# Recommender tower: lookups of 256 samples, one group ahead, with the products split in half banks

**Profile.** How to read it: one execution, slowest core, us unless ns; L and a number is a source line. 1 busy time by engine, 2 the same in 40 slices (tenths; PEclk the granted TensorE clock), 3 DMA queues, 4 the chain that set the end, 5 groups by cost and what they waited for, 6 DMA issues and landing times.

```text
span 414.0 us, 12674 instructions
## 1 busy us (share of the span) xinstructions
PE 358.6 (87%) x5504; PEld 285.4 (69%) x5504; DVE 218.5 (53%) x775; ACT 151.6 (37%) x259; POOL 271.3 (66%) x264
## 2 busy tenths in 40 slices
PE   0988877587959999947999999996999999997888
PEld 0766666466748888735787888784787888784766
DVE  4999983230518895330366889240376885330420
ACT  2454343014253434433223333553223343462222
POOL 4888887777777777777777777777777777100000
PEclk9999998959978999997999999998899999998999
DMA  8999384212172333252264333252264312020020
GB/s 196 249 238 244 90 230 111 53 53 57 48 218 75 119 100 80 56 136 56 55 160 115 103 106 99 54 137 61 54 167 116 100 46 52 22 85 3 5 70 0
DMA packets 21122, 41.58 MB, mean 100 GB/s; under 512 B 5866, under 2 KB 7538, under 8 KB 21068
## 3 DMA queue, kind: packets, MB, share of 16 engines
q1 hardware_dynamic: 12732, 23.72, 21.1%
q0 software_dynamic: 8192, 16.79, 16.2%
q10 hardware_dynamic: 144, 0.26, 0.5%
HBM read 40.75 MB, written 0.01 MB: 98 GB/s over the span
## 4 chain that ended last, share of the span: by engine, by line
PE 51%; POOL 34%; issue 12%; DMA 2%; ACT 1%
POOL rows L270 34%; PE lookup_ps L288 19%; PE gram_ps L315 8%; PE tower_ps L346 7%; PE tower_ps L354 5%; PE rows_ps L299 4%; PE tower_ps L344 3%; PE tower_ps L361 1%; DMA index<-in_ids_cols 1%; PE tower_ps L330 1%; PE rows_ps L465 1%; PE lookup_ps L458 1%; PE tower_ps L458 1%; DMA rows<-in_tbl,index 1%; ACT work L529 0%
## 5 line engine op out<-in xcount | busy, mean ns | idle before, releaser
L270 POOL DMA_INDIRECT rows<-in_tbl,index x256 | 270.4, 1056 | 82.0 <-issue 77.4
L665 DVE TENSOR_SCALAR one_hot<-ids_all,row_number 125x512 fp32r<-125x512 int32 x344 | 151.8, 496 | 24.4 <-PE lookup_ps L288 19.3
L288 PE MATMUL lookup_ps<-one_hot,part_hi 125*128 125x512 f32 x344 | 140.4, 408 | 16.9 <-DVE part_lo L653 10.3
L288 PE MATMUL lookup_ps<-one_hot,part_lo 125*128 125x512 f32 x344 | 136.1, 396 | 0.8 <-issue 0.8
L676 DVE STREAM_TRANSPOSE work<-work 128x32 f32<-128x32 f32 x416 | 54.3, 193 | 150.2 <-ACT work L511 149.6
L288 PEld LDWEIGHTS lookup_ps<-one_hot,part_hi 125*128 125x128 f32 x344 | 65.8, 191 | 33.0 <-issue 17.8
L486 ACT COPY features<-lookup_ps 128x512 f32<-128x512 f32 x40 | 46.6, 1172 | 102.1 <-PE lookup_ps L288 102.1
L288 PEld LDWEIGHTS lookup_ps<-one_hot,part_lo 125*128 125x128 f32 x344 | 65.8, 191 | 14.0 <-issue 1.2
L315 PE MATMUL gram_ps<-features 128*26 128x26 f32 x4096 | 52.8, 194 | 19.0 <-issue 12.7
L315 PEld LDWEIGHTS gram_ps<-features 128*26 128x26 f32 x4096 | 44.4, 105 | 32.1 <-issue 24.5
L346 PE MATMUL tower_ps<-work,w1z 105*128 105x256 f32 (+1 forms) x168 | 45.6, 411 | 0.0
(11 more groups left out here) (50 smaller groups left out, 115.6 us busy)
## 6 DMA issues: line engine op xcount, KB each, us to landing
ids_all<-in_ids_rows SPq DMA_DIRECT2D x39, 256.0 KB
rows<-in_tbl,index POOLq DMA_INDIRECT x256, 3.5
w1z<-in_w SPq DMA_DIRECT2D x8, 252.0 KB
w1z<-in_w SPq DMA_DIRECT2D x8, 240.0 KB
rows<-in_tbl SPq DMA_DIRECT2D x4, 448.0 KB
w1z<-in_w SPq DMA_DIRECT2D x8, 210.0 KB
work<-in_tbl SPq DMA_DIRECT2D x2, 560.0 KB
dense_t<-in_dense_cols SPq DMA_DIRECT2D x8, 128.0 KB, 2.6
```

What stands on the lines that cost most here:

```text
L270: nc.gpsimd.indirect_dma_start(rows[:, k % RING, i, :], None, tables[GATHERED[n]], bass.IndirectOffsetOnAxis(ap=index[:, tile * NG + n:til ...
L288: mm = nc.tensor.matmul(lookup_ps[k % 2][:], part[:, c, :], one_hot[:, i % SLOTS, :], start=(c == 0 and part is part_hi[u]), stop=(c == sl ...
L665: nc.vector.tensor_scalar(one_hot[:, i % SLOTS, :], ids_all[0:ROWS, k % IDS_RING, :], row_number[0:ROWS, int(slices[u] != min(slices)), pa ...
```

**Old kernel.**

| what | value |
|---|---|
| median of 3 runs | 416.33 us (416.06 to 420.6) |
| profiled execution, its own time | 416.11 us |
| its span in the profile | 414.0 us |
| TensorE (PE) matmuls | 358.6 us, 87% of the span |
| GpSimd (POOL) | 271.3 us, 66% |
| VectorE (DVE) | 218.5 us, 53% |
| ScalarE (ACT) | 151.6 us, 37% |
| mean granted clock of TensorE | 0.955 of full speed |
| shares of the chain that ended last | PE 51%, POOL 34%, issue 12%, DMA 2%, ACT 1% |

**Computes.**

```python
e = jnp.stack([tbl_0[ids[:, 0]], ..., tbl_25[ids[:, 25]]], axis=1)      # 2048 x 26 x 128
combined = jnp.concatenate([dense[:, None, :], e], axis=1)              # 2048 x 27 x 128
interactions = jnp.einsum('bnd,bmd->bnm', combined, combined)
z = jnp.concatenate([dense, interactions[:, TRIU_I, TRIU_J]], axis=1)   # 128 + 351
h = jnp.concatenate([z, dense], axis=1)                                 # 607
h = jnp.maximum(h @ W_top1 + b_top1, 0.0)                               # 512
h = jnp.maximum(h @ W_top2 + b_top2, 0.0)                               # 256
y = h @ W_top3
```

**Modification.** The first wide keeps its lookups of 512 samples. From group 2 on, lookups, 0/1 matrices, ids and the copies of the looked-up rows go by groups of 256 samples, so that the six groups have 516 slices of 256 columns in place of 258 of 512. Two tables share a PSUM bank, and the rings hold 16 matrices and 8 id rows of half the size. While group g is worked on, the lookups of group g + 1 write the other half of the feature rows. The products of a bank are issued in two halves of 64 matmuls, and the order on all engines is new: in each group lookups alternate with row turns, half banks and tower steps of the job before.

```diff
-SLOTS = 8
+SLOTS = 16
+IDS_RING = 8
 AHEAD = 3
-EARLY = 2
+EARLY = 4
...
-        ids_all = sb("ids_all", [P, IDS_RING, WIDE], I32)
-        one_hot = sb("one_hot", [ROWS, SLOTS, WIDE], F32R)
+        ids_all = sb("ids_all", [P, IDS_RING, GROUP], I32)
+        one_hot = sb("one_hot", [ROWS, SLOTS, GROUP], F32R)
...
+        def table_at(group, u):
+            return u if group < 2 else (group - 1) * NO + u
+
+        def slice_at(group, u, c):
+            return first_slice[u] + c if group < 2 else (group - 1) * NSLICES + first_slice[u] + c
+
...
+        def lookup_columns(k):
+
+            if k < NO:
+                return lookup_ps[k % 2][:]
+            return lookup_ps[k % 2][:, k // 2 % 2 * GROUP:(k // 2 % 2 + 1) * GROUP]

...
+            for group in range(1, GROUPS):
+                if group < LAST:
+                    for u in range(EARLY if group == 1 else 0, NO):
+                        load_ids(table_at(group + 1, u))
+                        if u == 1 and group >= 2:
+                            store_y(group - 2)
+                if group >= 2:
+                    load_dense(group)
+                load_w1z(group)
+            for job in range(GROUPS - 3, GROUPS):
...
-            def lookup(wide, u):
-                k = wide * NO + u
-                if wide == 0:
+            def lookup(group, u):
+                k = table_at(group, u)
+                if group == 0:
                     pe.wait_ge(hi_ready, u + 1)
                     pe.wait_ge(lo_ready, u + 1)
-                if k >= 2:
+                if group == 2 and u < EARLY:
+                    pe.wait_ge(lookup_copied, NO)
+                elif k >= 2:
                     pe.wait_ge(lookup_copied, k - 1)
                 for c in range(slices[u]):
-                    i = wide * NSLICES + first_slice[u] + c
+                    i = slice_at(group, u, c)
                     pe.wait_ge(one_hot_ready, i + 1)
                     for part in (part_hi[u], part_lo[u]):
-                        mm = nc.tensor.matmul(lookup_ps[k % 2][:], part[:, c, :], one_hot[:, i % SLOTS, :],
+                        mm = nc.tensor.matmul(lookup_columns(k), part[:, c, :], one_hot_of(i),
                                               start=(c == 0 and part is part_hi[u]),
                                               stop=(c == slices[u] - 1 and part is part_lo[u]))
                     mm.then_inc(one_hot_used, 1)
...
-            def gram(tile, r):
-                if r == 0:
+            def gram(tile, r, half):
+                if r == 0 and half == 0:
                     pe.wait_ge(rows_copied, (tile + 1) * TGROUPS)
                     pe.wait_ge(dense_copied, tile + 1)
-                    if tile % 4 == 0:
-                        pe.wait_ge(lookup_copied, (tile // 4 + 1) * NO)
-                if tile == 0:
+                    if tile % 2 == 0:
+                        pe.wait_ge(lookup_copied, table_at(tile // 2, NO - 1) + 1)
+                if half == 0 and tile == 0:
                     pe.wait_ge(gram_cleared, r + 1)
-                else:
+                elif half == 0:
                     pe.wait_ge(gram_copied, 2 * tile + r - 1)
-                for w in range(BANK_QUADS):
+                for w in range(half * BANK_QUADS // 2, (half + 1) * BANK_QUADS // 2):
                     for j in range(4):
-                        c, at = tile % 2 * TILE + j * BLOCK + r * BANK_QUADS + w, tile % 4 // 2 * SIDES
+                        c, at = tile % 2 * TILE + j * BLOCK + r * BANK_QUADS + w, tile // 2 % 2 * SIDES
                         mm = nc.tensor.matmul(gram_ps[r][j * BLOCK:j * BLOCK + SIDE, w * SIDE:(w + 1) * SIDE],
                                               features[:, c, at:at + SIDE], features[:, c, at + 1:at + NODES],
                                               start=True, stop=True)
-                mm.then_inc(gram_done, 1)
+                if half == 1:
+                    mm.then_inc(gram_done, 1)

...
+            gram(0, 0, 0)
+            turn_rows(1, 0)
+            turn_rows(1, 1)
+            gram(0, 0, 1)
+            lookup(2, 0)
+            gram(0, 1, 0)
+            turn_rows(1, 2)
+            turn_rows(1, 3)
+            gram(0, 1, 1)
+            lookup(2, 1)
+            gram(1, 0, 0)
+            lookup(2, 2)
+            gram(1, 0, 1)
+            gram(1, 1, 0)
+            lookup(2, 3)
+            gram(1, 1, 1)
+
+            for group in range(1, LAST):
+                even, odd, job = 2 * group, 2 * group + 1, group - 1
+
+                def ahead(u):
+                    if not (group == 1 and u < EARLY):
+                        lookup(group + 1, u)
+
+                ahead(0)
+                turn_rows(even, 0)
+                turn_rows(even, 1)
+                ahead(1)
+                turn_rows(even, 2)
+                turn_rows(even, 3)
+                ahead(2)
+                for n in range(ZSLICES):
+                    pairs(n, job)
+                ahead(3)
+                gram(even, 0, 0)
+                layer1(0, job)
+                gram(even, 0, 1)
+                ahead(4)
+                gram(even, 1, 0)
+                layer1(1, job)
+                gram(even, 1, 1)
+                ahead(5)
+                turn_rows(odd, 0)
+                turn_rows(odd, 1)
+                layer1(2, job)
+                turn_rows(odd, 2)
+                turn_rows(odd, 3)
+                ahead(6)
+                gram(odd, 0, 0)
+                layer1(3, job)
+                gram(odd, 0, 1)
+                ahead(7)
+                gram(odd, 1, 0)
+                layer2(0, job)
+                gram(odd, 1, 1)
+                layer2(1, job)
+                ahead(8)
+                layer3(job)
+                ahead(9)
+
+            even, odd, job = 2 * LAST, 2 * LAST + 1, LAST - 1
+            for n in range(ZSLICES):
+                pairs(n, job)
+            turn_rows(even, 0)
+            turn_rows(even, 1)
+            layer1(0, job)
+            turn_rows(even, 2)
+            turn_rows(even, 3)
+            layer1(1, job)
+            gram(even, 0, 0)
+            layer1(2, job)
+            gram(even, 0, 1)
+            gram(even, 1, 0)
+            layer1(3, job)
+            gram(even, 1, 1)
+            turn_rows(odd, 0)
+            turn_rows(odd, 1)
+            layer2(0, job)
+            turn_rows(odd, 2)
+            turn_rows(odd, 3)
+            gram(odd, 0, 0)
+            layer2(1, job)
+            gram(odd, 0, 1)
+            gram(odd, 1, 0)
+            layer3(job)
+            gram(odd, 1, 1)
...
+                if group == 0:
+                    out = bass.AP(features, SIDES - NO + u, [[GROUP * WIDTH, P], [NODES, 2], [WIDTH, GROUP]])
+                    nc.scalar.copy(out, lookup_columns(k).rearrange("p (h s) -> p h s", h=2)).then_inc(lookup_copied, 1)
+                else:
+                    nc.scalar.copy(features[:, :, group % 2 * NODES + SIDES - NO + u], lookup_columns(k)).then_inc(lookup_copied, 1)
...
+            def make_table(group, u):
+                for c in range(slices[u]):
+                    make_one_hot(group, u, c)
+
+            make_table(2, 0)
+            make_table(2, 1)
+            make_table(2, 2)
             turn_products(0)
+            make_table(2, 3)
+            make_table(2, 4)
             turn_products(1)
+            make_table(2, 5)
+            for group in range(1, LAST):
+                if group > 1:
+                    for u in range(2, 6):
+                        make_table(group + 1, u)
+                make_table(group + 1, 6)
+                turn_products(2 * group)
+                for u in range(7, NO):
+                    make_table(group + 1, u)
+                turn_products(2 * group + 1)
+                if group < LAST - 1:
+                    make_table(group + 2, 0)
+                    make_table(group + 2, 1)
+            turn_products(2 * LAST)
+            turn_products(2 * LAST + 1)
```

More of the change, by code:

```diff
@@ L21 @@
 WIDE = 2 * GROUP
-WIDES = B // WIDE
 RING = 12
-IDS_RING = 4
 BLOCK = 32
@@ L69, in step_at, with build @@
     return job * NSTEPS + STEPS[kind] + n
-def build(nc, dense_cols, ids_rows, ids_cols, tables, w1, w2, vectors, y):
+def build(nc, dense_cols, ids_wide, ids_rows, ids_cols, tables, w1, w2, vectors, y):
     slices = [tables[f].shape[0] // ROWS for f in ONE_HOT]
@@ L169, in build, with ids_place, ids_holder, slice_place @@
         NSLICES = first_slice[NO]
+        def ids_place(k):
+            return 2 * k if k < NO else k + NO
+        def ids_holder(place):
+            return place // 2 if place < 2 * NO else place - NO
+        def slice_place(i):
+            return 2 * i if i < NSLICES else i + NSLICES
+        def slice_holder(place):
+            return place // 2 if place < 2 * NSLICES else place - NSLICES
+        def table_at(group, u):
+            return u if group < 2 else (group - 1) * NO + u
+        def slice_at(group, u, c):
```

(161 more changed lines are left out.)

61 lines of the change are left out of this document (removed).

**Forecast.** TensorE sets the time from about 187 us, gathers bounding only the first half. Group 1 ends at 118 us, groups 2 to 6 at 47 each reach 353; 27, 19 and 2 more give 401 us, range 387 to 415.

**After the run.** Faster: a run takes 4.5% less time than it did.

The changed kernel takes 396.3 us (median of 4 runs, 395.46 to 397.52) against 416.19 us before: a ratio of 0.9547, 95% interval 0.9486 to 0.9609, or 19.9 us less.

What follows compares the result with a forecast made beforehand.

Steps and rivals of the forecast that it cites:

- The cause named: Whole kernel: no arithmetic removed; TensorE gets lookups where it waited, and the last group's lookups move ahead.
- Gathers set the first half: First half: a gather every 1.25 us, 40 us to a group; TensorE needs about 45, so gathers bound only there.
- Groups 0 and 1: Start: group 0's lookups end at 60.7 us, its products with four lookups at about 80, group 1 at 118.
- Groups 2 to 6: Middle groups: 47 us each, from half a wide, 46.2, less some 2 of idle and clock, plus 2.5 for lookups.
- the price of narrow lookups: Groups 2 to 6: half-width lookups add 2.5 us to each group, taken as a bound.
- the bound of row turns: Narrow lookups: at most the 0.128 us of a 128-column row turn with its weight load, against 0.115 at half width.
- the rival, weight loads that don't hide: Narrow lookups: 0.145 us each, 31 us over 1032, eating the gain; time near 420 us; no chance of its own given.
- A wait of 1 to 2 us at a group's start: Group start: VectorE's matrices follow the product turns, so TensorE may wait 1 to 2 us.
- VectorE's matrices: Matrices at 256 columns: about 0.27 us each, estimated from 496 ns at 512, against 0.23 to 0.26 for TensorE's pair.
- The end: After groups 2 to 6, at 353 us, only products and tower are left: 27 us, then 19, for 399 of span.
- Group 7's term: Last group: without lookups it takes 27 us.

**Why the prediction was right, and where its steps missed.**

The time was forecast at 401 us, with 387 to 415 as its range, and came out at 396.3, 0.9547 of before (0.9486 to 0.9609). The cause named was the right one: TensorE got lookups to do where it had waited for gathers, copies and VectorE.

**The main cause: work moved into the gather-bound first half.** At 214.5 us the changed kernel has done the products of tiles 0 to 7, the towers of groups 0 to 2 (jobs 0 to 2) and the lookups of groups 0 to 4. The kernel before had then done the same products, but of the third wide's 39.3 us of lookups only one table, 3.7 us, and it still lacked 4.4 us of job 2's last layers. Half of 39.3 is group 4's share, so the lead is 19.7 - 3.7 + 4.4 = 20.4 us of TensorE's work, at the pace of the kernel before. Most of it is idle time put to use: 17.0 us less of it between 60 and 210.7 us. From there to the end before took 199.6 us and after takes 181.0, 18.6 less: all of the gain, and some 2 us more, was made by 214.5 us. With the lookups of groups 2 to 4 alone put back into their own groups the kernel took 414.2 us, against 392.75 with the same load order and lookups ahead: 21 us lost, TensorE waiting 13.3 us for gathers, and the idle time and clock of the first half back at their old values. That run ended job 2 at 216.7 us without any of group 4's lookups; with lookups ahead job 2 and those lookups, 20.6 us of work, were done by 214.9. Executions of the two kernels at the same mean clock, 0.983, took 409.57 and 413.02 us without and 396.86 us with lookups ahead, so the clock alone isn't the cause.

**Gathers set the first half: right.** Before, the chain followed GpSimd until 184.6 us; TensorE waited for tile 7's rows until 187.06. When 30 unused matmuls kept TensorE busy through an earlier wait of the kernel before, its clock between 80 and 100 us went from 0.74 to 1.00 and it still waited for the same rows until 188.25 us. A higher clock ahead of a gather didn't bring its rows sooner; work that doesn't need the gather helps.

**Groups 0 and 1: right to 80 us, then 6 short.** Group 0's products with four lookups were forecast to end at 80 us and ended at 80.6. Group 1 was forecast to end at 118 us, and its lookups ended at 124. Its 38 us are about a later group's 47 less four lookups, with no term for waits or clock of its own; the window from 80 to 100 us shows a clock of 0.83 and 3.5 us idle. The clock is at half (0.50) from 85.0 to 91.7 us, 0.8 us behind a wait of 2.5 us for ScalarE's copies. The Trainium skill (TensorE: Matmul & The Clock Gate, "HAM oscillation — how this bites in real kernels") says that waits between bursts of matmuls bring the lower clock. The trace fits that.

**Groups 2 to 6: put at 47 us each, measured 45.1, 45.0, 45.1, 46.3 and 47.2.** The term mis-sized is the price of narrow lookups, 2.5 us a group by the bound of row turns (0.128 us each, against 0.115 for half of a 512-column lookup; over the 172 lookups of a group that is 2.2, not 2.5). The trace has 16 lookups of 256 columns in 1.90 us against 3.69 for 512, or 0.119 us against half of 0.231; the narrow form alone in the old order cost 5.3 us over six groups, 0.9 a group. So the rival, weight loads that don't hide and make it 0.145 us to a lookup, is out. The bound itself was loose: row turns of 128 columns go at 0.87 us for 8, 0.109 each, once they don't wait. The trace of the kernel before has this pace too (start us, duration us):

```profile
230.50 0.44 PE rows_ps L299 x4
```

It was also read from another kind of matmul: row turns are in float32, lookups in the kernel's other form, F32R. Float32 matmuls of 256 columns go at 0.217 us (six in 1.30), twice the row turns' 0.109, with weights as wide, so the moved columns and not the weight load seem to set the row turns' pace. The Trainium skill (TensorE: Matmul & The Clock Gate, "LDWEIGHTS (loading the stationary operand)") lets a weight load's time go by its columns, and for 128 its formula gives 107 ns, an estimate. No matmul with such a load goes faster than 0.109 us in the traces, which fits but doesn't show that the load is the limit.

**A wait of 1 to 2 us at a group's start: right in place, one cause missed.** At the start of group 4's loop the chain leaves TensorE for 8.5 us (215.0 to 223.5), first for VectorE's matrices (nine in 2.59 us, 0.29 each, put at 0.27), then, for 3.3 us, for the load of the dense features, queued behind a store and eight id loads. The prediction didn't look at that queue. TensorE itself waits 1.0 us there, as other steps fill the time, and 0.9 to 2.4 us at the start of groups 2 to 6; with the load moved first a group takes 45.0 us, and the kernel 392.75 (0.9518 of before, 0.9418 to 0.9617).

**The end: 353 us for the last lookups came out (353.1); group 7 took 23.7 us to the end of its products (376.8) and not 27; the last job took 18.8, put at 19.** The 353 is luck: the misses of group 1 (6 late) and of groups 2 to 6 (6 early in sum) cancelled. Group 7's term is the one that shows in the total.

**Not foreseen: where spreading pays.** Late groups in the order before also lost time, to gaps at and inside the long runs of products. Over the whole span, before and then after (total us, times, longest us):

```profile
PE gram_ps L315 <- issue: 12.7, 15, 2.2
```

```profile
PE gram_ps L348 <- issue: 1.6, 2, 1.3
```

Of the 12.7 us, 9.6 stand inside runs of 128 matmuls, in nine gaps, and the rest ahead of one; after the change 1.6 us are left. Halving the runs is not what removes most of them: with whole runs again, but lookups and tower steps between them, 3.1 us stand inside. In the second half the change paid this back, as far as the runs tell, with narrower lookups and the waits at a group's start, so that a group takes 46.2 us before (two in 92.4) and, on average of the last three, 46.2 after. A block of narrow lookups in groups 5 to 7 cost 11.6 us against spread ones: late groups depend on the spreading, too, once lookups are narrow.

What stays open: with 30 unused matmuls added at one wait near 81 us, the kernel before was 4.7 us faster (ratio 0.9868, 0.9751 to 0.9984), with a better clock and shorter gaps in the products behind 200 us; that the added instructions moved those gaps is argued below, not shown. And the half banks, whose removal took the kernel to 403.33 us (0.9643, 0.952 to 0.9767), have an effect of some 4 to 7 us that the intervals don't settle.

**What to carry to other kernels.**

Where one engine feeds another at a fixed pace for the first part of a kernel, look for work of the waiting engine that doesn't need the feed, and give it a second buffer so that it can be done early; what counts is how much of it is done when the feed stops binding, here 20 us. Price a narrower tile by the nearest rows, but look also at how the engines that prepare it come into the order: here the next cost was a small load queued behind others. A rate gained ahead of a wait for something else, as the clock between 80 and 100 us, gave nothing here.

**What the runs showed of the hardware that was not expected.**

- TensorE's busy time was the same to 0.1 us (358.6) in both kernels by chance: more, narrower lookups on one side and less time at the lower clock on the other (mean clock 0.955 and 0.983) both move it, and nothing ties them.
- Runs of 128 matmuls of 26 columns had nine gaps of 0.4 to 2.2 us inside them, 9.6 us in all, for which the profile's list of waits names no releaser. The packets in the trace do: each of the nine ends 1.3 to 1.6 us after a 16 KB packet of the instruction queue (q8) has landed. So do all 37 gaps over 0.25 us inside runs of products in the eight traces of this case, 1.2 to 1.6 us after a landing. That TensorE had run out of instructions is the plain reading; no run changes the instruction loads alone. With lookups and tower steps in between, 1.6 us of gaps was left.
- 30 added matmuls near 81 us went with a clock of 1.00 between 259 and 303 us, 0.92 without them. Without them TensorE stops for 2.23 us inside a run, from 285.55 to 287.78 us, and the half clock begins at 286.8; the instruction packet lands at 286.44, 1.3 us ahead of the gap's end. With them the packet lands at 284.33, ahead of the run, which starts at 285.26, and gap and half clock are gone. That the added instructions shifted the loads against the products fits this, and no run tests it.
